# Three instead of four second-choice scatters per token step, the rest spread over the expert tiles

### Which function is being tuned?

```python
x = x + L0_gnn(layernorm(x), adj)      # adj @ x, W1, rmsnorm, silu, W2
x = x + L0_ffn(layernorm(x))

# L0_ffn
gate_logits = xf @ Wg + bg
top_w, top_i = jax.lax.top_k(gate_logits, 2)
top_w = jax.nn.softmax(top_w, axis=-1)
w_dense = jnp.sum(jax.nn.one_hot(top_i, E) * top_w[..., None], axis=1)
for e in range(E):
    h = jax.nn.gelu(xf @ W1[e] + b1[e], approximate=False)
    out = out + w_dense[:, e:e + 1] * (h @ W2[e] + b2[e])
```

### What was edited?

Only GpSimd's order of work changes. Before, each step s of the token stage from 3 to 16 scatters the four second choices of group s - 3, 56 in all, and the last 8 go out one per three results from result 8. After, each of these 14 steps scatters the next three of the 64 second choices, 42 in all, and the 22 left go out two per five results, from before result 6 to before result 58.

```diff
-        LATE_SECOND = G - 2
+        SECONDS_FROM = 3
+        SECONDS_LEFT = 3 * (G + 1 - SECONDS_FROM)
...
+            def second(n):
+                dispatch(n // JT, n % JT, 1)
+
...
                 if live(s - 2):
                     dispatch(s - 2, 0, 0)
                     dispatch(s - 2, 1, 0)
-                if live(s - 3) and s - 3 < LATE_SECOND:
-                    dispatch(s - 3, 0, 1)
-                    dispatch(s - 3, 1, 1)
+                if s >= SECONDS_FROM:
+                    second(3 * (s - SECONDS_FROM))
                 for g in STATS_AT.get(s, ()):
                     pow_ln1(g)
                 if live(s + 2):
...
                 if live(s - 2):
                     dispatch(s - 2, 2, 0)
                     dispatch(s - 2, 3, 0)
-                if live(s - 3) and s - 3 < LATE_SECOND:
-                    dispatch(s - 3, 2, 1)
-                    dispatch(s - 3, 3, 1)
-
+                if s >= SECONDS_FROM:
+                    second(3 * (s - SECONDS_FROM) + 1)
+                    second(3 * (s - SECONDS_FROM) + 2)
 
             for i in range(NT):
-                if i == LAST_RANKS + 1:
+                late = i - (LAST_RANKS + 2)
+                if late == -1:
                     for j in range(JT):
                         dispatch(G - 1, j, 0)
-                n = (i - LAST_RANKS - 4) // 3
-                if i % 3 == (LAST_RANKS + 4) % 3 and 0 <= n < (G - LATE_SECOND) * JT:
-                    dispatch(LATE_SECOND + n // JT, n % JT, 1)
+
+                n = SECONDS_LEFT + late // 5 * 2 + (late % 5 == 2)
+                if late >= 0 and late % 5 in (0, 2) and n < G * JT:
+                    second(n)
                 if i == TILES:
```

### What did one profiled run look like?

How to read it: one execution, slowest core, us unless ns; L and a number is a source line. 1 busy time by engine, 2 the same in 40 slices (tenths; PEclk the granted TensorE clock), 3 DMA queues, 4 the chain that set the end, 5 groups by cost and what they waited for, 6 DMA issues and landing times. The chain is left out here.

```text
span 526.1 us, 14004 instructions
## 1 busy us (share of the span) xinstructions
PE 476.7 (91%) x3693; PEld 424.3 (81%) x3693; DVE 348.6 (66%) x1486; ACT 262.2 (50%) x812; POOL 364.5 (69%) x334
## 2 busy tenths in 40 slices
PE   3597899999999998958799999999999999999990
PEld 2473667777777776748799999999999999999990
DVE  5748787666666666655867766666666666666651
ACT  1122233222222222415577777777777777777770
POOL 2423368888888887777777765555568888888884
PEclk9886999999999999978999999999999999999996
DMA  7991012222222221223344332222235555555430
GB/s 249 372 294 31 31 53 73 73 72 78 63 68 62 68 78 43 68 64 79 96 109 113 106 97 77 66 72 70 57 53 67 71 73 72 71 72 71 57 35 2
DMA packets 54577, 45.03 MB, mean 86 GB/s; under 512 B 9521, under 2 KB 46039, under 8 KB 54502
## 3 DMA queue, kind: packets, MB, share of 16 engines
q1 hardware_dynamic: 36480, 26.11, 18.3%
q0 software_dynamic: 16592, 17.13, 16.7%
q10 hardware_dynamic: 1430, 0.88, 0.5%
HBM read 25.75 MB, written 19.25 MB: 86 GB/s over the span
## 5 line engine op out<-in xcount | busy, mean ns | idle before, releaser
L703 ACT ACTIVATE gelu_t<-ps,block_w 128x128 f32<-128x128 f32 x568 | 162.7, 369 | 38.3 <-PE ps L605 38.3
L605 PE MATMUL ps<-slot_t,block_w 128*128 128x128 f32 x1136 | 152.3, 278 | 4.2 <-ACT slot_t L697 4.1
L391 POOL DMA_INDIRECT dispatched_rows<-payload,row_idx x128 | 128.7, 1006 | 36.0 <-issue 33.1
L620 PE MATMUL ps<-experts,gelu_t 128*128 x1136 | 151.5, 277 | 0.5 <-ACT gelu_t L703 0.5
L605 PEld LDWEIGHTS ps<-slot_t,block_w 128*128 128x128 f32 x1136 | 139.8, 194 | 5.4 <-ACT slot_t L697 5.4
L620 PEld LDWEIGHTS ps<-experts,gelu_t 128*128 128x128 f32 x1136 | 139.1, 193 | 1.0 <-issue 0.9
L403 POOL DMA_INDIRECT out_y<-y_out,slot_rows x71 | 112.8, 1588 | 23.7 <-issue 21.3
L400 POOL DMA_INDIRECT out_y<-y_out,slot_rows x71 | 70.7, 996 | 46.0 <-DVE y_out L990 36.9
L983 DVE TENSOR_TENSOR y_bias<-ps,block_w 128x128 f32<-128x128 f32 x142 | 41.5, 292 | 85.2 <-PE ps L620 84.2
L971 DVE COPY block_w<-experts 128x644 f32 x142 | 70.7, 498 | 1.4 <-issue 1.2
L530 PE MATMUL ps<-w2e,hidden 128*128 128x136 f32 x512 | 67.1, 279 | 0.0
(11 more groups left out here) (135 smaller groups left out, 447.8 us busy)
## 6 DMA issues: line engine op xcount, KB each, us to landing
slot_rows<-dispatched_rows SPq DMA_DIRECT2D x142, 66.5 KB
xs<-in_x SPq DMA_DIRECT2D x16, 256.0 KB, 7.4
xs_t<-in_x_t SPq DMA_DIRECT2D x16, 256.0 KB, 3.1
experts<-in_f_w SPq DMA_DIRECT2D x16, 256.0 KB, 5.1
out_y<-y_out,slot_rows POOLq DMA_INDIRECT x142, 3.3
adj_in<-in_adj_t SPq DMA_DIRECT2D x16, 128.0 KB, 5.0
dispatched_rows<-payload,row_idx POOLq DMA_INDIRECT x128, 2.4
dispatched_rows<-pad_rows SPq DMA_DIRECT2D x18, 66.5 KB
```

What stands on the lines that cost most here:

```text
L391: pool.indirect_dma_start(rows[k], bass.IndirectOffsetOnAxis(row_idx[:, g, j * TOP_K + k:j * TOP_K + k + 1], 0), payload[:, g * JT + j, 0: ...
L605: mm = pe.matmul(bank((2 * i + c // 2) % FH_BANKS, c % 2 * SLOTS, SLOTS), block_w[:, i % BLOCKS, c * P:(c + 1) * P], slot_t[:, i % 2, :], ...
L620: mm = pe.matmul(bank(Y_BANK + i % 2, 0, P), gelu_t[:, i % 2, c, :], experts[:, bass.ds(at + (OW2 + c * P), P)], start=(c == 0), stop=(c = ...
L703: act.activation(gelu_t[:, i % 2, c, :], ps[:, (2 * i + c // 2) % FH_BANKS, c % 2 * SLOTS:(c % 2 + 1) * SLOTS], ACT.Gelu, bias=block_w[:, ...
```

### What were the times without the change?

| what | before |
|---|---|
| median of 3 runs (lowest to highest) | 526.97 us (526.31 to 528.96) |
| the profiled execution: its time, its span | 527.95 us, 526.1 us |
| granted TensorE clock, mean over the span | 0.966 |
| TensorE (PE) busy | 476.7 us, 91% |
| VectorE (DVE) busy | 348.6 us, 66% |
| ScalarE (ACT) busy | 262.2 us, 50% |
| GpSimd (POOL) busy | 364.5 us, 69% |
| scatters into the tables (L391) | 128, mean 1006 ns busy |
| first-choice results (L400) | 71, mean 996 ns busy |
| second-choice results, adding (L403) | 71, mean 1588 ns busy |

### Did it help?

Run time went down by 1.1%.

The changed kernel takes 521.44 us (median of 4 runs, 520.55 to 522.72) against 527.25 us for the kernel before (median of 4, 526.31 to 528.96): a ratio of 0.9888 with a 95% interval of 0.9852 to 0.9924. It is 5.8 us faster.

A forecast was written before the change was run, and what follows sets the result against it. The prediction took GpSimd to bound the token stage and its adding scatters the second half; TensorE's regained wait, 7.4 us counted as 6.5 us, gave 527.0 - 6.5 = 520.5 us, range 515 to 527.

The forecast's parts named there:

- GpSimd sets the step: Token stage: GpSimd is full and sets the pace, steps of about 12 us, one scatter costing 1.27 us.
- Not all of 17.8 us comes back: Token stage: 14 scatters free 17.8 us of GpSimd time; a GpSimd step of about 10.8 us would lie below TensorE's need.
- TensorE wins back 0.53 us a step where it waits for agg_r: Token stage, quadratic form: TensorE's wait for agg_r hangs on GpSimd's rrms; 0.53 us a step, 7.4 us over 14 steps.
- The first and last steps give less: Token stage: the first and last steps may give less, so 6.5 us was counted instead of 7.4 us.
- 6.5 us in sum: Whole kernel: the token stage's gain is the only one counted, 527.0 - 6.5 = 520.5 us.
- The 14 scatters fit among the first-choice tiles: First-choice expert tiles: 17.8 us more GpSimd work fits into idle time, as GpSimd waited 36.9 us for finished results there.
- main risk: Early tiles: GpSimd falls behind, second-choice tiles load late, most of 17.8 us lands on the path; about 538 us, slower 0.09.
- The second half only shifts: Second half, once the first choices have landed: its pace of 1.90 us per adding scatter stays and it only shifts.
- GpSimd's adds pace it: Second half: GpSimd's adding scatters set the pace, 1.90 us each.

### Why was the prediction right, and which of its steps were not?

The forecast was 520.5 us; 521.44 us were measured, against 527.25 us before. The main cause is the one it named: in the token stage GpSimd was full and set the step, and with three second-choice scatters a step instead of four it no longer does in the steady steps. They went from 12.41 us to 12.02 us, and the 142 tiles behind the token stage start, run and end earlier by what it gains, 3.8 and 5.5 us in two profiled executions of the changed kernel. The rest of the gain isn't the steps' but that of GpSimd's closing drain, the instruction that ends its program: from the start of the last scatter to the end of the span it was 6.6 us instead of 8.5 us, 1.8 us less. (The timed medians differ by 5.8 us, so that about 4 us are left for the steps; the spans of the first two profiles differ by 6.3 us, of which 0.7 us was there before a step got shorter.)

- **GpSimd sets the step: right.** Before, its 8 scatters and 2 powers with their issue time filled the 12.41 us. In a step in which it waits for nothing after the change either, 7 scatters and 2 powers took 11.10 us. One power of about 1 us in the place of the scatter, read by nobody, made this step 12.06 us, and the steady steps 12.06 us as well; two powers made the steady steps 13.06 us and the kernel 531.86 us, with no scatter more. So it was GpSimd's time, and only what goes beyond about 12.0 us costs.
- **Not all of 17.8 us comes back: right.** 14 scatters of 1.27 us are 17.8 us, and 0.39 us a step came back in the steady steps. With two scatters a step instead of three the step stayed at 12.03 us: below 12.0 us GpSimd is no longer what holds it. What does was not isolated by a run; TensorE, busy 70.08 us of the 72.13 us of six such steps, is the likely one.
- **TensorE wins back 0.53 us a step where it waits for agg_r, a tile that VectorE writes: wrong.** The 5.3 us counted there were still 5.0 us after the change. One wait of 2.5 us in them has another cause, a table that VectorE computes at step 12; the rest, 0.35 us a step, isn't GpSimd's. What went away was VectorE's wait for GpSimd's second power: 13.4 us in seven steps before, none after. VectorE then has prod, the product that TensorE sums for the mean square, ready in time. In the step before the table it was done at 192.96 us before, and TensorE's sum began at 193.01 us; after, it was done at 188.69 us, long before TensorE came to the sum at 190.05 us. Counted from the start of TensorE's second layer, which comes ahead of it, the sum began 193.01 - 190.86 = 2.15 us behind it before, and 190.05 - 188.20 = 1.85 us after, which in this step is 0.30 of the 0.39 us. The wrong wait had nearly the right size: 0.53 us forecast, 0.39 us measured.
- **The first and last steps give less: wrong.** They gave more: steps 4 and 5 together 1.9 us and steps 14 and 15 together 2.0 us. It was step 12 that took 1.7 us back (14.74 us against 13.04 us), because the table's hold-up, which GpSimd's lateness had mostly covered, now stands in full; the forecast had no term for it.
- **6.5 us in sum: near, by luck.** The steps gave 3.8 to 5.5 us, and a term that the forecast put at nothing, the drain, gave 1.8 us.
- **The 14 scatters fit among the first-choice tiles: right, but with little to spare.** GpSimd's idle time ahead of these results fell by 17.8 us, and TensorE waited no longer. The room is about 32 us, and the 22 scatters take 28 us. With two scatters per step and 36 left, GpSimd fell behind, VectorE waited 15.1 us for slots, and the kernel took 533.28 us: the outcome that the forecast named as its main risk, GpSimd falling behind among the early tiles, came one scatter a step further on. With the 22 in one piece, it took 539.3 us.
- **The second half only shifts: right; that GpSimd's adds pace it: not shown.** The adds came 1.89 us apart after and 1.90 us before. But first-choice results, for which GpSimd waits, come 1.90 us apart too, and GpSimd alone can add every 1.85 us.

### What carries over to other kernels?

An engine that is full gives back only what the next limit leaves: here 0.39 us of 1.27 us in a steady step. Where the engine stays full, the whole comes back, as in steps 4 and 14 here (1.39 and 1.28 us), so look at the steps one by one. Before moving work into another stretch, count its room (the other engine's period less this engine's work, times the periods) and keep the longest hold-up under what the buffers cover. When the first limit is gone, look again at single stalls that it hid: moving a 3 us computation of VectorE out of TensorE's way was worth about 1 us at most in the kernel before and 3.4 us in the changed one.

### What did the runs show of the hardware that was not expected?

GpSimd's closing drain is no constant. It ended 6.7 us behind the record of the last scatter in the kernel before, 4.8 us in the kernel with the changed order (5.0 us with a memset at its end), 5.4 us with two scatters a step and 36 left, 5.5 us with one scatter per two results, 2.8 us with all 22 at once, and 3.0 us in both kernels that have four scatters a step and the last eight two per five results; the number of scatters is the same in all of them. Kernels that differ only in VectorE's order have the same drain (6.7 us with the table at step 12 and at step 13), and unread powers on GpSimd don't change it (4.8 us with one and with two a step). It hangs on where GpSimd's scatters stand, and it is worth up to 3.7 us of the time: with the places of the last eight second-choice scatters alone changed, the kernel took 524.14 us against 527.51 us. How the order sets it isn't shown by any run; a memset behind the last scatter ran at once and left the drain nearly as it was.

The last result had landed well before the drain's end: SyncE, which waits for all of them, goes on 2.9 us after the start of the last scatter (516.1 against 513.20 us), while the scatter's record is 1.55 us long. The Trainium skill, "Perfetto Trace Analysis", section "DMA Instruction — SWDGE (GPSIMD)", says that such a record ends when GpSimd has written the last descriptor, and not when the data has moved; the trace agrees.

After TensorE's wait of 2.28 us at step 12, the granted clock in the profile of the changed kernel was 0.66 from 200 to 205 us, that is, partly at 1.2 GHz. In the second profiled execution of the same kernel the wait was 2.29 us and the clock stayed at 1.00 (2.4 GHz), and step 13, just behind the wait, took 11.23 us instead of 12.90 us. With the table moved, there was no such wait and the clock stayed at 1.00 there. Why the clock fell in one of the two executions alone isn't shown.
